# Graph attention with two residual norms: ranks and one-hots ahead of the merge, forward copies ahead of the output's scaling, quarter sums ahead of the last tile

### What is the reference?

```python
def gat(h, a, kernel, attention_kernel, attention_kernel_2, bias):
    feats = jnp.einsum('bnf,hfo->bhno', h, kernel)
    f_self = jnp.einsum('bnf,hfd->hbnd', h, attention_kernel)
    f_other = jnp.einsum('bnf,hfd->hbdn', h, attention_kernel_2)
    a_h = a[None]
    masked = a_h * jnp.einsum('hbnd,hbdm->hbnm', f_self, f_other)
    masked = jnp.where(masked >= 0, masked, 0.2 * masked) / jnp.sqrt(jnp.float32(ATT))
    masked = masked + jnp.where(a_h == 0, jnp.float32(-1000000000.0), jnp.float32(0.0))
    attn = jax.nn.softmax(masked, axis=-1) * jnp.where(a_h == 0, jnp.float32(0.0), jnp.float32(1.0))
    out = jnp.einsum('bhnm,bhmo->bhno', jnp.transpose(attn, (1, 0, 2, 3)), feats)
    out = jax.nn.relu(out + jnp.transpose(bias, (0, 2, 1, 3)))
    return jnp.transpose(out, (0, 2, 1, 3)).reshape(-1, N, H * OUT)

x = layernorm(x + gat(x, adj, ...), axis=-1)
deg = jnp.clip(jnp.sum(adj, axis=2, keepdims=True), 1.0, None)
x = layernorm(x + jnp.matmul(adj / deg, x), axis=-1)
```

### What does the change do?

In a period of VectorE, `ranks` of the next graph moves ahead of `merge_tops` and of `last_scale`, and each one-hot is built in two instructions, one for each half of the tiles; TensorE waits for each half by itself. The merge's two products of denominators stay ahead of `list_rows`, and the rest of `merge_factors` comes behind it. On ScalarE, `copy_forward` moves ahead of `last_normalise`. On TensorE, `sum_quarters` moves from behind the last tile of the extraction to ahead of its transposes. The gathers of the last tile fetch 92 rows in place of 128, and the slots left over are cleared once at the start.

```diff
--- before.py
+++ after.py
@@ -532,8 +532,8 @@
                     if t % 2 == 0:
                         pool.wait_ge(index_ready, KG * b.j + t // 2 + 1)
                     for s in range(NS):
-                        gather(gathered[b.p][:, NS * t + s, :], table[b.p], index[b.p][:, t, s:s + 1], N,
-                               slots_loaded[b.p])
+                        gather(gathered[b.p][0:ROWS[t], NS * t + s, :], table[b.p], index[b.p][0:ROWS[t], t, s:s + 1],
+                               N, slots_loaded[b.p])
 
             def gather_lists(b):
                 pool.wait_ge(list_index_ready, b.j + 1)
@@ -646,11 +646,14 @@
                 if t % 2 == 1:
                     last.then_inc(keys_ps_ready, 1)
 
-            def extract(b, tiles, between=None):
+            def extract(b, tiles, served=None):
+
 
                 for t in tiles:
-                    if between and t == tiles[0] + 3:
-                        between()
+                    if served and t == tiles[0] + 3:
+                        share_tops(served)
+                    if served and t == tiles[0] + 5:
+                        sum_quarters(served)
                     transpose_tile(b, t)
                     if t > tiles[0]:
                         keys_of_tile(b, t - 1)
@@ -698,8 +701,9 @@
                 pe.wait_ge(dense16_ready, b.j + 1)
                 pe.matmul(dense_ps[:, 0:T], ones[:, :], dense16[b.p][:, :], start=True, stop=True)
                 for i, onehot in enumerate((onehot_g, onehot_l)):
-                    pe.wait_ge(onehot_ready, 2 * b.j + i + 1)
                     for t in range(T):
+                        if t % (T // 2) == 0:
+                            pe.wait_ge(onehot_ready, 4 * b.j + 2 * i + t // (T // 2) + 1)
                         first, end = (t == 0, t == T - 1) if i else (t % 3 == 0, t % 3 == 2)
                         for k in range(3):
                             sent = proj_upper[b.p][:, t, SELF:ID + 1] if k == 0 else sent_rest_upper[:, k - 1, t, :]
@@ -830,10 +834,10 @@
 
             def period(b, next_b, after_next):
                 if next_b:
-                    extract(next_b, range(EARLY, T), lambda: share_tops(b))
+                    extract(next_b, range(EARLY, T), b)
                 else:
                     share_tops(b)
-                sum_quarters(b)
+                    sum_quarters(b)
                 return_states(b)
                 if next_b:
                     rank_rows(next_b)
@@ -984,10 +988,10 @@
                 if b.j:
                     last_deviation(batches[b.j - 1])
                 factors(b)
+                if next_b:
+                    copy_forward(next_b)
                 if b.j:
                     last_normalise(batches[b.j - 1])
-                if next_b:
-                    copy_forward(next_b)
                 if after_next:
                     copy_xT(after_next)
                     copy_proj(after_next, range(0, 3))
@@ -1044,6 +1048,9 @@
             dve.memset(zero_row[:, :], 0.0)
             dve.memset(eps[:, :], EPS)
             dve.memset(span[:, :], 0.0)
+
+            for p in range(2):
+                dve.memset(gathered[p][:, NS * (T - 1):SN, :], 0.0)
             dve.memset(proj[0][:, G0:, :], 0.0)
             dve.memset(proj[1][:, G0:, :], 0.0)
             setup = chain(dve, setup_step, 0)
@@ -1146,10 +1153,14 @@
                                   ).then_inc(dense16_ready, 1)
                 dve.tensor_scalar(list_penalty[b.p][:, :], times_served[:, :], 0.5, -BIG, ALU.is_lt, ALU.mult)
                 s.after(a_long)
+                if b.j:
+
+                    dve.wait_ge(returned_ps_ready, b.j)
                 for onehot, of in ((onehot_g, place[:, 0, :]), (onehot_l, long_place[:, :])):
-                    dve.tensor_tensor(onehot[:, :, :], of.unsqueeze(2).broadcast_to([P, T, P]),
-                                      place_iota[:, :].unsqueeze(1).broadcast_to([P, T, P]), ALU.is_equal
-                                      ).then_inc(onehot_ready, 1)
+                    for t0, t1 in HALVES:
+                        dve.tensor_tensor(onehot[:, t0:t1, :], of[:, t0:t1].unsqueeze(2).broadcast_to([P, t1 - t0, P]),
+                                          place_iota[:, :].unsqueeze(1).broadcast_to([P, t1 - t0, P]), ALU.is_equal
+                                          ).then_inc(onehot_ready, 1)
                 assert s.count == STEPS_RANK, s.count
 
             def list_rows(b):
@@ -1337,13 +1348,15 @@
                                          by_row(factor[:, k, :])[:, t0:t1].unsqueeze(3)
                                          .broadcast_to([P, t1 - t0, HEADS, OUT]), ALU.mult)
 
-            def merge_factors(b, s, attend):
+            def den_parts(b, s, attend):
                 dve.wait_ge(factor_ready, b.j + 1)
                 attend.after(STEPS_ATTEND)
                 s(dve.tensor_tensor(den[:, 0, :], factor[:, 0, :], row_den[:, :], ALU.mult))
-                a = s(dve.tensor_tensor(by_half(den[:, 1, :]), by_half(factor[:, 1, :]), returned[:, :, :, DEN:TOP],
-                                        ALU.mult))
-                s.after(a)
+                s(dve.tensor_tensor(by_half(den[:, 1, :]), by_half(factor[:, 1, :]), returned[:, :, :, DEN:TOP],
+                                    ALU.mult))
+
+            def merge_factors(b, s):
+                s.after(s.count)
                 a = s(dve.tensor_tensor(den_sum[:, :], den[:, 0, :], den[:, 1, :], ALU.add))
                 s.after(a)
                 a = s(dve.reciprocal(den_sum[:, :], den_sum[:, :]))
@@ -1585,14 +1598,15 @@
                 if next_b:
                     take_keys(next_b, (5,))
                     kinds(next_b)
+                if next_b:
+                    ranks(next_b)
+                merge = merge_tops(b)
                 if b.j:
                     last_scale(batches[b.j - 1])
-                merge = merge_tops(b)
-                if next_b:
-                    ranks(next_b)
-                merge_factors(b, merge, attend)
+                den_parts(b, merge, attend)
                 if next_b:
                     list_rows(next_b)
+                merge_factors(b, merge)
                 merge_sums(b, merge)
                 if next_b:
                     quarters = quarter_rows(next_b)
```

### Where does the old version spend its time?

The page is one execution under the profiler, slowest core; times in us unless marked ns, Lnnn a source line. Parts: engine busy times, 40 slices in busy tenths (PEclk is TensorE's granted clock), DMA queues, the critical chain, the costliest instruction groups (busy, mean ns, idle before and its releaser), DMA issues.

```text
span 590.6 us, 13627 instructions
## 1 busy us (share of the span) xinstructions
PE 401.0 (68%) x5170; PEld 376.7 (64%) x5170; DVE 424.8 (72%) x1150; ACT 301.9 (51%) x596; POOL 391.0 (66%) x365
## 2 busy tenths in 40 slices
PE   4865755579676696769656985778657975391263
PEld 4765754569666695769656985678656974281263
DVE  7216525986878679976978678867788598878645
ACT  2651733145676268636684577636663668215411
POOL 4177777867775778777876778677757787670000
PEclk9996978879977899779888898779778998576668
DMA  7895696848985797959793897679784983321201
GB/s 243 267 333 214 147 296 165 250 132 246 258 233 152 195 246 188 301 153 211 243 295 100 239 271 203 205 202 253 191 275 106 245 248 73 76 47 12 55 1 27
DMA packets 75652, 112.13 MB, mean 190 GB/s; under 512 B 45796, under 2 KB 57798, under 8 KB 75558
## 3 DMA queue, kind: packets, MB, share of 16 engines
q1 hardware_dynamic: 64550, 87.85, 45.4%
q0 software_dynamic: 11008, 23.05, 22.6%
HBM read 101.26 MB, written 9.61 MB: 188 GB/s over the span
## 4 chain that ended last, share of the span: by engine, by line
PE 37%; DVE 36%; DMA 15%; issue 5%; ACT 3%; POOL 1%; DVEq 0%; SPq 0%; ACTq 0%; POOLq 0%
PE mid L814 15%; DMA adj_in<-in_adj_dram 12%; PE mid L643 7%; PE ring L624 6%; PE misc L706 6%; DVE onehot_g L1150 2%; PE mid L612 2%; DMA gathered<-table,quarter_index 2%; DVE prod L1225 1%; DVE keys L1090 1%; ACT adjT L890 1%; DVE work L1335 1%; DVE prod L1131 1%; DVE work L1361 1%; DVE work L1380 1%
## 5 line engine op out<-in xcount | busy, mean ns | idle before, releaser
L525 POOL DMA_INDIRECT gathered<-table,index x192 | 222.8, 1161 | 76.6 <-issue 48.4
L890 ACT CAST adjT<-ring 128x1536 fp8e4<-128x1536 bf16 x96 | 134.0, 1405 | 98.2 <-PE ring L624 65.6
L525 POOL DMA_INDIRECT gathered<-table,list_index x96 | 110.2, 1147 | 47.4 <-issue 25.9
L814 PE MATMUL mid<-x_parts,adjT 128*128 128x192 bf16 (+3 forms) x1152 | 118.0, 264 | 27.3 <-DVE x_parts L1400 26.0
L624 PE MATMUL ring<-ident_bf,adj_in 128*128 128x128 bf16 (+3 forms) x1152 | 90.3, 238 | 60.8 <-DMA adj_in<-in_adj_dram 36.7
L814 PEld LDWEIGHTS mid<-x_parts,adjT 128*128 128x128 fp8e4 (+3 forms) x1152 | 108.1, 105 | 31.4 <-DVE x_parts L1400 27.4
L624 PEld LDWEIGHTS ring<-ident_bf,adj_in 128*128 128x128 bf16 (+3 forms) x1152 | 80.3, 112 | 67.5 <-DMA adj_in<-in_adj_dram 41.3
L643 PE MATMUL mid<-key_mat,adjT 128*128 128x128 f16 (+1 forms) x1248 | 94.5, 233 | 12.9 <-ACT adjT L890 10.1
L643 PEld LDWEIGHTS mid<-key_mat,adjT 128*128 128x128 fp8e4 (+1 forms) x1248 | 83.2, 106 | 16.3 <-issue 8.5
L1090 DVE MAX8 keys<-mid 128x8 f32<-128x252 f32 x96 | 36.0, 416 | 45.0 <-PE mid L643 45.0
L1005 ACT ACTIVATE work<-work,inv_degree 128x64 f32<-128x64 f32 x96 | 28.2, 340 | 67.5 <-DVE work L1408 67.5
(11 more groups left out here) (209 smaller groups left out, 680.1 us busy)
## 6 DMA issues: line engine op xcount, KB each, us to landing
adj_in<-in_adj_dram SPq DMA_DIRECT2D x88, 750.0 KB
table<-proj SPq DMA_DIRECT2D x8, 704.0 KB
adj_in<-in_adj_dram SPq DMA_DIRECT2D x8, 468.8 KB
gathered<-table,index POOLq DMA_INDIRECT x192
x_in<-in_x_dram SPq DMA_DIRECT2D x8, 352.0 KB
gathered<-in_x_dram SPq DMA_DIRECT2D x8, 352.0 KB
out_dram<-work SPq DMA_DIRECT2D x8, 352.0 KB
gathered<-table,list_index POOLq DMA_INDIRECT x96
```

The source lines that it names most:

```text
L525: pool.indirect_dma_start(dst, None, src, bass.IndirectOffsetOnAxis(ap=index, axis=0), bounds_check=last, oob_is_err=False).then_inc(semap ...
L814: last = pe.matmul(mid[0:ROWS[t], g % 2, 256 * (t % 2):256 * (t % 2) + 3 * F], adjT[b.p][0:ROWS[c], c, P * t:P * t + ROWS[t]], x1_upper[0: ...
L890: act.copy(adjT[b.p][:, :, P * t:P * t + ROWS[t]], ring[:, t % 2, :, 0:ROWS[t]], saturate=False).then_inc(adjT_ready, 1)
```

### What were the times without the change?

| what | before |
| --- | --- |
| median time (3 runs: 587.56, 594.21, 591.36) | 591.36 us |
| profiled execution: its own time, its span | 592.36 us, 590.6 us |
| mean granted TensorE clock | 0.839 of full speed |
| busy: TensorE, VectorE, GpSimd, ScalarE | 68%, 72%, 66%, 51% |
| chain that ended last: TensorE, VectorE, DMA | 37%, 36%, 15% |
| of it, waits for adjacency loads | 12% |

### Did it help?

The kernel now needs 0.94% more time.

The kernel after took 592.23 us (median of 22 runs, 588.26 to 596.31), the kernel before 588.83 us (22 runs, 584.62 to 594.21) beside it. The ratio is 1.0094, with a 95% interval of 1.007 to 1.0119: 0.9% slower, some 5.5 us, where 11 us less were forecast. The profiled execution of the kernel after took 595.31 us.

A forecast was written before the change was run, and what follows sets the result against it. Each period of about 63 us was bound by TensorE waiting on adjacency loads, then by nearly gapless VectorE work. Savings of 1.6 us in seven periods, 11 us, took 591 to 580; predicted 580.5 us, range 573 to 590.

The forecast's parts named there:

- The root's wait: ScalarE's root waited 2.81 us for VectorE; with the 4.07 us scaling moved, this wait should shrink without being used up.
- the way to the other side: ScalarE's scaling delays root and projection's table: 1.5 us lost in seven periods, nothing gained, 602 us; slower by over 1%: 0.07.
- The quarter sums: On TensorE, summing ahead of the last tile's transposes brings the last keys and all behind them some 1.4 us earlier.
- The reordered ranks: On VectorE, the 0.6 us gap before the list rows shrinks; with two more instructions, 0.2 us is counted.

### Why was the prediction wrong?

**Main cause.** The change made the kernel 0.9% slower (592.23 us against 588.83 us in the medians) because the output's scaling on ScalarE, 4 us for 12 instructions, now runs between the forward copy and the copies that the next projection needs, and the projection comes late. With only ScalarE's swap of these two made in the kernel before, the time was 602.29 us, 1.9% more than the kernel before beside it. With the changed kernel and 11 of the 12 scaling instructions left out it was 585.65 us, 0.4% less. So the scaling in that place costs 8 to 11 us, and it turns a gain into a loss.

**How it costs that much.** ScalarE works in the order written. In that order the scaling stood ahead of the transposed x before the change as well, but there it ran while ScalarE would have waited for TensorE's forward matmuls. After, the forward copy, which waits for these matmuls, goes first, then come 4 us of scaling, and only then the transposed x is copied, on which TensorE's projection waits 3.4 us. While TensorE did nothing its granted clock fell from 1.00 to 0.50, and the projection's 24 float32 matmuls took 8.03 us in place of 4.14 us. In the kernel before the projection began at 314.97, was done near 319.1, and TensorE then had 4.07 us to spare. In the same period of the kernel after it began 2.4 us later, at 317.41, which that slack would have held; with 3.9 us more for the matmuls it ended at 325.44. So the aggregation starts later: from the last keys to the first aggregation matmul it was 26.7 us, against 23.6 us before. One part of that is not explained: from the projection's last copy to the aggregation's first transposes TensorE stood idle 0.95 to 2.6 us in these periods (1.09 us in the one followed here), where it was 0.05 us before, and in four of the five the profile names nothing that it waited for.

By these runs the clock is the larger half of it. With the projection's transposes written three times over, so that TensorE worked through most of the wait, the clock stayed at 1.00, the projection took 4.14 us, and the time fell to 587.3 us, although the scaling stood where the change had put it: about 6.3 of the 8.1 us. Both figures are uncertain by some 3 us, so the share is not settled; by the stretch from the last keys to the aggregation, 24.9 us in that run, it is 1.8 of 3.1 us. The Trainium skill (TensorE: Matmul & The Clock Gate, section "HAM oscillation — how this bites in real kernels") describes waits between stretches of matmuls that make each next stretch start at the lower clock; the rows here agree, with 0.50 behind a wait of 3.4 us and 1.00 without it.

**The step that failed.** The prediction said that the scaling "now stands in front of the projection's copies, but its root waited 2.81 us for VectorE", so "I expect that wait to shrink without being used up". It read the slack at the wrong place. The 2.81 us were ScalarE's idle time ahead of one instruction, the root of the norm, which stands behind half of the projection's copies; what mattered was TensorE's slack behind the projection, 4.07 us. The later start alone, 2.4 us, fits into it; with the fall of the clock, 3.9 us more, it does not. The root's wait was used up too: in each of the five periods with a slow projection ScalarE came to the root late, and VectorE waited 0.4 to 1.1 us for it (2.9 to 3.3 us with the swap made alone), against 0.3 us before. The prediction did name the scaling running past the root as the way to the other side, at 602 us, but with nothing about the clock and a chance of 0.07. That the swap alone came to 602.29 us is luck: that figure was 591 us and seven times 1.5 us, while the runs show five periods with 5.3 us more from the last keys to the aggregation, a part of which the loads gave back.

**The quarter sums: right in kind, too large in size.** The forecast was 1.4 us in each of seven periods, 9.8 us. Moved alone, they made the kernel 7.4 us faster (582.8 us), about 1.06 us a period. VectorE's wait for the sum, which before stood in five periods and not in seven, 10.9 us in all, was gone, and the loads took nothing back: TensorE's waits for them were 37.2 us against 36.7 us. Inside the full change a part of this overlaps with another effect. The late projection gives the adjacency loads more time (their waits fell from 36.7 to 22.7 us), and that alone, without the sums, shortens the stretch from the exponentials to the last keys from 11.9 us to 9.4 us, as short as in the full change (9.4 us): with ScalarE's order alone swapped, VectorE does not wait for the sum either. Between two kernels with the rest of the change and most of the scaling left out, the sums were worth 0.8%, 4.8 us (585.65 us with them moved, 589.25 us without).

**The reordered ranks: nothing gained.** The forecast was 0.2 us a period, 1.4 us in all. With the scaling mostly left out and the sums put back, so that the ranks, the halves and the shorter gathers were what was left of the change, the time was 589.25 us, 0.4% more than before with an interval of 0.0% to 0.8%, and the stretch from the last keys to the aggregation was 23.6 us, as before. VectorE has the same instructions and four half one-hots of 0.95 us in place of two of 1.75 us. Its wait for the forward rows was 6.9 us in all in place of 9.0 us, and with the sums moved alone it was 7.3 us; more of the merge now comes behind that wait. A small new wait is the ranks' own for TensorE: in four periods of the kernel after, TensorE's matmuls for the returned states, which stand ahead of the ranks' counts, began behind an idle time of 2.1 to 3.0 us and took 4.0 us at a mean clock of 0.58 in place of 2.5 us at 1.00 in most periods before, and VectorE waited 1.4 us in all. Whether a small part of the time is lost here is not settled.

**What adds up, and what stays open.** By ratios: the sums alone -1.3%, the ranks and the rest about +0.4%, the scaling's place +1.4%. That is +0.5%, where +0.9% was measured; the intervals of the runs are wide enough for the difference. Moving the scaling ahead of the merge's exponentials gave 587.63 us only; VectorE then waited about 0.8 us a period for those exponentials, 5.9 us in all, which is a part of what is missing. That run left a small cost of the ranks' part open too.

### What carries over to other kernels?

When an instruction is moved ahead of another on an engine that works in order, the one that it passes does not vanish: list everything behind it and who waits for that, and take the slack at the engine that would wait, not at the engine that is moved about. A wait put in front of a stretch of matmuls should be priced with the matmuls at half clock: here 3.4 us of waiting cost another 4 us. And test the parts of a bundle by themselves: here one part by itself was worth a gain of 1.3% and was hidden by another.

### What was not expected of the hardware?

The projection stayed at the lower clock to its end: in the kernel after, in the period that was read closely, over 8.1 us the granted clock was 0.50 although TensorE was busy for 8.02 us of them, and the median matmul took 527 ns against 326 ns in the kernel before. I had also not expected that redundant work pays: 24 more transposes in each of five periods, 2.6 us of TensorE time each in four of them (4.04 us for 36 against 1.47 us for 12), made the changed kernel 1.1% faster.
